# Mamba scan kernel on Trainium2: B's diagonal matrices built in DRAM by scattered 4-byte writes and read back by DMA

**Trace summary.** The page is one execution under the profiler, slowest core; times in us unless marked ns, Lnnn a source line. Parts: engine busy times, 40 slices in busy tenths (PEclk is TensorE's granted clock), DMA queues, the critical chain, the costliest instruction groups (busy, mean ns, idle before and its releaser), DMA issues. The chain is left out here.

```text
span 1057.8 us, 17427 instructions; the slowest of 8 cores (1053.2 to 1057.8 us)
## 1 busy us (share of the span) xinstructions
PE 933.5 (88%) x6894; PEld 729.5 (69%) x6896; DVE 859.3 (81%) x869; ACT 628.9 (59%) x990; POOL 835.9 (79%) x541
## 2 busy tenths in 40 slices
PE   4789999999999999999999999999988986988334
PEld 1567777877787778777877787777877775955212
DVE  3198998889889898989889898988877956667786
ACT  2857765686668665867586668567855511523224
POOL 0498899999999998999899989999999952031611
PEclk9899999999999999999999999999999996998557
DMA  6500170036002501340142015100620027100000
GB/s 148 140 21 1 36 195 2 1 102 180 1 12 76 155 1 31 100 111 1 42 121 80 1 42 157 43 21 2 190 65 11 1 87 219 41 1 1 1 1 20
DMA packets 39872, 65.11 MB, mean 62 GB/s; under 512 B 21616, under 2 KB 28528, under 8 KB 35056
## 3 DMA queue, kind: packets, MB, share of 16 engines
q1 hardware_dynamic: 39792, 64.01, 21.6%
HBM read 60.07 MB, written 3.93 MB: 61 GB/s over the span
## 5 line engine op out<-in xcount | busy, mean ns | idle before, releaser
L1007 POOL TENSOR_TENSOR m_h<-m_h,m_c_b 128x1024 f32<-128x1024 f32 x255 | 596.5, 2367 | 39.2 <-DVE m_h L1114 39.2
L1114 DVE TENSOR_TENSOR_SCAN m_h<-arena,m_bu 128x1024 f32<-128x1024 f32 x256 | 571.3, 2272 | 68.4 <-PE m_bu L493 59.8
L832 ACT ACTIVATE arena<-m_delta,m_a_neg 128x504 f32<-128x504 f32 x512 | 330.5, 706 | 56.3 <-DVE m_h L1114 56.1
L512 PE MATMUL m_y<-m_ident,m_h 128*128 128x128 f32 x2048 | 272.5, 276 | 11.9 <-POOL m_h L1017 10.3
L493 PE MATMUL m_bu<-arena,m_duT 64*128 64x256 f32 x2048 | 267.7, 395 | 17.0 <-DVE m_h L1114 16.7
L512 PEld LDWEIGHTS m_y<-m_ident,m_h 128*128 128x128 f32 x2048 | 227.8, 141 | 79.3 <-issue 71.5
L493 PEld LDWEIGHTS m_bu<-arena,m_duT 64*128 64x128 f32 x2048 | 184.6, 187 | 70.8 <-DVE m_h L1114 32.2
L1036 POOL TENSOR_TENSOR arena<-m_ident,m_xp 128x1024 f32<-128x1024 f32 x32 | 60.9, 1906 | 13.0 <-ACT m_xp L896 13.0
L566 PE MATMUL m_bank_q<-m_w_in,m_xg 128*128 128x128 f32 x512 | 62.6, 275 | 0.3 <-DVE m_sz L1143 0.3
L566 PEld LDWEIGHTS m_bank_q<-m_w_in,m_xg 128*128 128x128 f32 x512 | 59.7, 192 | 0.8 <-DVE m_sz L1143 0.5
L658 PE MATMUL m_bank_q<-m_w_out,m_sz 128*128 128x256 f32 x224 | 53.5, 382 | 0.0
(11 more groups left out here) (324 smaller groups left out, 1139.9 us busy)
## 6 DMA issues: line engine op xcount, KB each, us to landing
m_c_b<-c_scr SPq DMA_DIRECT2D x32, 1024.0 KB, 7.0
m_xg<-in_xT SPq DMA_DIRECT2D x32, 128.0 KB, 3.9
m_xtok<-in_x SPq DMA_DIRECT2D x8, 512.0 KB, 8.8
m_cg<-in_cT SPq DMA_DIRECT2D x8, 512.0 KB, 7.4
w_ternary<-m_tern_w SPq DMA_DIRECT2D x8, 256.0 KB, 4.2
t_w<-w_ternary SPq DMA_DIRECT2D x2, 1024.0 KB, 6.4
m_w_in<-in_w_in SPq DMA_DIRECT2D x2, 512.0 KB, 6.2
m_tern_w<-in_w_fc SPq DMA_DIRECT2D x4, 256.0 KB, 3.5
```

The source lines that it names most:

```text
L512: last = nc.tensor.matmul(tile_of(y[:], 2 * half + b), h[:, s % H_RING, b, n], ident[:], start=(m % 8 == 0 and n == 0 and b == 0), stop=(m ...
L832: nc.scalar.activation(dA[:, block_no % DA_RING, :, n, :, 1:], by_tile(delta[:, k % DELTA_RING, :])[:, :, :, 1:], ACT.Exp, scale=a_neg[:, ...
L1007: nc.gpsimd.tensor_tensor(h[:, s % H_RING], h[:, s % H_RING], c_b[:, nq].rearrange("p n (h b t) -> p h b n t", h=2, t=P)[:, half], ALU.mul ...
L1114: nc.vector.tensor_tensor_scan(h[:, s % H_RING].rearrange("p b n t -> p (b n t)"), dA[:, block_no % DA_RING, half * 2:half * 2 + 2].rearra ...
```

**Old kernel.**

| | before |
|---|---|
| median of 3 runs | 1060.98 us (1060.31 to 1061.38) |
| profiled execution, its own time | 1059.78 us |
| its span on the slowest core | 1057.8 us |
| PE busy | 933.5 us, 88% |
| VectorE (DVE) busy | 859.3 us, 81% |
| ScalarE (ACT) busy | 628.9 us, 59% |
| GpSimd (POOL) busy | 835.9 us, 79% |
| packets of SP's DMA queue | 39792, 64.01 MB, 21.6% of 16 engines |
| spread (L1036) | 32 times, 1906 ns each |

**Task.**

```python
x_dbl = jnp.einsum('bdl,ed->ble', xc, W_x)
dt, Bm, Cm = jnp.split(x_dbl, [DT_RANK, DT_RANK + D_STATE], axis=-1)
delta = jax.nn.softplus(dt_projected + b_dt)
def step(state, inp):
    d_t, b_t, c_t, u_t = inp
    dA = jnp.exp(d_t[..., None] * A)
    state = dA * state + (d_t * u_t)[..., None] * b_t[:, None, :]
    y_t = jnp.einsum('bdn,bn->bd', state, c_t)
    return (state, y_t)
```

**Modification.** Group 0 keeps its four `spread` operations. From group 1 on, B's values are copied by eight DMAs (one for each of 2 batch halves and 4 token tiles, each 64 rows of 16 values of 4 bytes) onto the diagonals of a scratch in DRAM that was zeroed once at the start (four DMAs, from a zeroed tile), and four DMAs read a quarter each (128 rows of 4 runs of 1 KB, 512 KB in all) into the place where `spread` wrote. All are issued by SP. The off-diagonal zeros are never written again. SP's order for a group becomes: C's store, the eight scatters, then quarter 0 of the diagonals, C's quarter 0, quarter 1, C's quarter 1, and later quarters 2 and 3 in the same way.

```diff
+DIAG = QT * NS * SEQ
...
+                sp.wait_ge(h_zero, 1)
+                for nq in range(4):
+                    sp.dma_start(b_scr[0:P * DIAG].rearrange("(p r f) -> r p f", r=4, f=DIAG // 4)[nq],
+                                 h[:, 0].rearrange("p b n t -> p (b n t)")).then_inc(cleared, 16)
+
+                def scatter(g):
+
+                    for b in range(2):
+                        lines = b_scr[b * SEQ * DIAG:b * SEQ * DIAG + SEQ * (DIAG + 1)].rearrange("(p f) -> p f", f=DIAG + 1)[:, 0:DIAG].rearrange(
+                            "p (q n t) -> p q n t", q=QT, t=SEQ)
+                        for tau in range(QT):
+                            sp.dma_start(lines[:, tau, :, 0], b_of[b * SEQ:(b + 1) * SEQ, tau, :], allow_slow_non_contiguous=True).then_inc(scattered, 16)
+
+                def diag_load(g, nq):
+                    at = 4 * g + nq
+                    gone, there = divmod(at - DIAG_RING, 4)
+
+                    sp.wait_ge(bu_ready, SLOTS * gone + 24 + 2 * there + 2)
+                    sp.dma_start(diag[:, at % DIAG_RING].rearrange("p q n t -> p q (n t)"),
+                                 b_scr[0:P * DIAG].rearrange("(p q n t) -> p q (n t)", q=QT, n=NS, t=SEQ)[:, :, nq * QN * SEQ:(nq + 1) * QN * SEQ]).then_inc(diag_in[nq], 16)
...
+                        if g:
+
+                            sp.wait_ge(xp_copied, 2 * g + 2)
+                            if g == 1:
+                                sp.wait_ge(cleared, 64)
+                            if g > 1:
+                                for nq in range(4):
+                                    sp.wait_ge(diag_in[nq], 16 * (g - 1))
+                            scatter(g)
                         sp.wait_ge(c_stored, 32 * g + 32)
                         for nq in range(2):
+                            if g:
+                                if nq == 0:
+                                    sp.wait_ge(scattered, 128 * g)
+                                diag_load(g, nq)
                             if j >= 0:
 
                                 sp.wait_ge(weighed, SLOTS * j + 24 + 2 * nq + 2)
...
                         for nq in range(2, 4):
+                            if g:
+                                diag_load(g, nq)
...
-                        pe.wait_ge(diag_ready, 4 * j + nq + 1)
+                        if j:
+                            pe.wait_ge(diag_in[nq], 16 * j)
+                        else:
+                            pe.wait_ge(diag_ready, nq + 1)
...
-                            act.wait_ge(diag_ready, 4 * g)
+                            if g == 1:
+                                act.wait_ge(diag_ready, 4)
+                            else:
+                                act.wait_ge(scattered, 128 * (g - 1))
...
+                nc.gpsimd.memset(h[:, 0], 0.0).then_inc(h_zero, 1)
...
-                            if m == POOL_DIAG_OWN[3]:
+                            if j == 0 and m == POOL_DIAG_OWN[3]:
                                 spread(j, 3)
...
-                                if m == POOL_DIAG[nq]:
+                                if g == 0 and m == POOL_DIAG[nq]:
                                     spread(g, nq)
...
                         dve.wait_ge(zero_ready, 1)
+                        dve.wait_ge(cleared, 64)
```

More of the change, by code:

```diff
@@ L264, in load_over_states, with mamba @@
         sp.dma_start(self.w_o, self.io["w_o"]).then_inc(self.out_in, 16)
-def mamba(nc, io, x_out, xT_out, c_scr, s_acc, w_dram, hand):
+def mamba(nc, io, x_out, xT_out, c_scr, b_scr, s_acc, w_dram, hand):
     with ExitStack() as ctx:
@@ L334, in mamba @@
             "duT_copied diag_ready")
+        (h_zero, cleared, scattered) = sem("h_zero cleared scattered")
+        diag_in = sem("diag0_in diag1_in diag2_in diag3_in")
         (dA_ready, bu_ready, scanned, weighed, skip_scaled, skip_added, summed, gated, back_ready, back_copied) = sem(
@@ L2438, in decoder @@
     c_scr = dram("c_scr", (NS, GT))
+    b_scr = dram("b_scr", (P * DIAG + SEQ,))
     x1T, x1 = dram("x1T", (DM, OWN)), dram("x1", (OWN, DM))
@@ L2443, in decoder @@
             hand = Handover(nc, ctx, io, x1)
-            mamba(nc, io, x1, x1T, c_scr, s_acc, (w1, w2), hand)
+            mamba(nc, io, x1, x1T, c_scr, b_scr, s_acc, (w1, w2), hand)
             after_scan(nc, io, s_acc, w1, w2, hand, out, out_stored)
```

**Outcome.** The kernel now needs 5.3% more time.

| | before | after |
|---|---|---|
| median | 1061.18 us (4 runs) | 1119.36 us (4 runs) |
| ratio after / before | | 1.0528, 95% interval 1.0488 to 1.0567 |
| spans of the eight cores | 1053.2 to 1057.8 us | 1088.5 to 1112.2 us |

A forecast was written before the change was run, and what follows sets the result against it. It took GpSimd and TensorE to bound the scan together. From 1061 us it took 25 us for spreads moved off GpSimd and added 2 us, expecting at most a little waiting: 1038 us, range 1020 to 1130.

The forecast's parts named there:

- the window of 34 us: On SP's queue: scatter can start at 323 us, TensorE asks for new quarter 0 at about 357, leaving 34 us.
- the gain from the work taken off GpSimd: In the scan: four spreads, 7.6 us, leave GpSimd in each of seven groups, 53 us; 3.5 us per group, 25 us, returns.
- The scatter takes 11 us, or 22 at twice the price.: On the DMA engines: a group's 8192 4-byte packets take 11 us at 21.5 ns each, 22 us at twice that.
- Quarter 0 with C's quarter 0 takes about 9 us more.: Loads after the scatter: diagonals' quarter 0 and C's quarter 0 add about 9 us, which just fits the window.
- Slower by 90 ns a packet: 1176 us.: 4-byte DRAM writes cost about 90 ns: scatter 47 us, first quarters some 20 us late, about 1176 us; slower's chance 0.41.
- the 3 us that the forecast left: Before TensorE needs quarter 0: scatter at twice the price, 22 us, plus about 9 us of loads, just fits 34 us.

**Why the prediction was wrong.**

The main cause of the slowdown is that the next group's diagonals, the first one above all, land too late for TensorE. On SP's queue a chain of eight scatters of 4-byte writes (8192 packets), their landing, and a 512 KB load has replaced one GpSimd operation. In 36 of 56 cases (seven groups on eight cores) TensorE starts on the new group within 0.5 us of the landing of its first quarter, and it idles 41 us a core right before the first uses of the new quarters. That is as much as its idle time in the scan grew against the kernel with the readback alone (64.4 against 23.9 us). With half of the scatters the kernel took 1054.94 us (ratio 0.9930 to the kernel before), with all of them 1119.36 us (1.0528). The same eight scatters without the readback cost nothing (0.9916), nor did the readback without the scatters (0.9928), against 0.9915 with neither. The step of the forecast that failed is the window of 34 us for that chain; it was 25.8 us. A second step was too large, the gain from the work taken off GpSimd: 9 us, not 25.

Point by point:

- **"GpSimd and TensorE bound the time together; 53 us off GpSimd gives 25 us."** Too high. With GpSimd's operations that spread B gone and no DMA in their place the kernel took 1051.84 us, 0.85% or 9 us less. In groups 2 to 6 the period only went from 102.0 to 101.7 us, although GpSimd was busy for 96.6 of 100 us: it then waited 5.2 us more a period for the scan. TensorE, busy for 98 us in both kernels, set the pace, and GpSimd kept up with it. About 7 of the 9 us come from the last group, 96.1 to 89.0 us, where TensorE has less to do. The row that told it stood in the profile before: in a whole period TensorE's transposes waited 0.9 us for GpSimd. An engine that binds makes others wait for it; a busy share near 100% does not show that by itself.
- **"TensorE asks for the new quarter 0 at about 357 us, so the window is 34 us."** This step failed, and it turned the sign. I timed TensorE's slot by GpSimd's slots (a slot is one of the 32 half blocks of a group); but GpSimd runs 8 us behind. In the trace of the kernel before, SP's store of C, then TensorE and GpSimd between 347 and 361 us:

```profile
320.70 1.19 SPq L437 DMA_DIRECT2D c_scr<-m_c_rows  x2
```

```profile
347.78 2.00 PE L493 MATMUL m_bu<-arena,m_duT 64*128 64x256 f32 x16
```

```profile
355.95 4.70 POOL L1007 TENSOR_TENSOR m_h<-m_h,m_c_b 128x1024 f32<-128x1024 f32 x2
360.60 1.43 POOL L1017 TENSOR_TENSOR m_h<-m_skip,m_h 128x256 f32<-128x256 f32 x2
```

  The products of slots 0 and 1 start at 347.8 us on TensorE; GpSimd weighs these slots from 356.0 and adds their skip at 360.6. C's store went out at 320.7 and the first scatter could follow 1.4 us later, so the window was under 26 us here; over all cores and groups of the kernel before it was 25.8 us (median; 19.6 to 30.7). In the kernel after, the time from the first scatter's issue to the landing of quarter 0 was 26.1 us (18.8 to 32.8). That fits into 34 us in every case, and into the real window only in some.
- **"The scatter takes 11 us, or 22 at twice the price."** This held. From the first scatter's issue to the last packet's start 13.6 us passed (median). To the first load's issue it was 18.0 us, because SP then waited for the writes to land. Between the two lie 4.6 us (median; 3.3 to 8.2) with no packet of the scatter starting. The Trainium skill (DMA: Bandwidth & Descriptors, section Anatomy of one DMA — SWDGE (gpsimd) path), which describes DMAs issued by GpSimd, puts most of a DMA's fixed cost of about 2 us into the receipt of the last write, heaviest for HBM. The trace fits that in kind for these DMAs issued by SP, with 4.6 us instead of 2, but it does not show what fills them.
- **"Quarter 0 with C's quarter 0 takes about 9 us more."** About right: quarter 0 landed 6.7 us after its issue (median of 56 cases; 3.9 to 14.6), C's quarter 0 10.8 us after that same issue. With all of the scatters the chain of 26.1 us does not fit into 25.8 us; with half of them it took 16.4 us and did. What had no term is the quarters behind: after the scatters all loads are free to go at once, and in this crowd quarter 2 took 16.8 us to land (9.4 with the readback alone). TensorE started on it right at its landing in 49 of 56 cases, and that is 12.4 of its 41 us.
- **"Slower by 90 ns a packet: 1176 us."** The right side, but not for its reason: it needed a scatter of 47 us. The 4-byte packets took 28 ns each on an engine (median over cores and groups), far from 90. The measured 1119 us lie inside the stated range of 1020 to 1130 us, but its upper end was there for such packets, so this is no support for the working.
- **What was not thought of.** The stall feeds on itself in two ways. TensorE's clock drops to its lower level with a stall: on the slowest core (4) the scan had 58 us at 1.2 GHz, against 3 us on the slowest core (5) before, and 16 matmuls took 3.78 us instead of 2.00. TensorE was busy for 790.7 us in the scan (mean of eight cores), 14.9 us more than with the readback alone. And SP reached C's store late: it waited 43.1 us in six waits for an earlier weight store to land, and 19.9 us before the change (after, then before: us, times, longest):

```profile
SPq L129 <- DMA w_ternary<-m_tern_w: 43.1, 6, 11.6
```

```profile
SPq L129 <- DMA w_ternary<-m_tern_w: 19.9, 6, 4.3
```

  So in some groups the chain began 8 us later (15 us instead of 23 before slot 31). Why that store is slow, while its own core's scatters do not run, was not tested; traffic of the other cores is my guess.

**What to carry to other kernels.**

Take the time at which an operand is needed from the engine that uses it, and not from the slots of another engine in the same schedule: here the two were 8 us apart, more than the 3 us that the forecast left (31 of 34 us). A DMA chain that replaces an operation of an engine has to fit as a whole into the window between its input and its use: issue, packets, landing, and the load with everything else that the queue releases at that moment. And before work is taken off an engine that is 97% busy, look at who waits for it: if nobody does, its time is worth next to nothing (here 0.3 us of a period of 102 for 7.6 us of work).

**What the runs showed of the hardware.**

- The cost of a scatter of 4-byte elements was not proportional to its packets as seen by SP: four DMAs of 1024 packets each were issued in 3.2 us (median), eight in 10.1 us (up to 20.5). A single issue took 0.68 us (median), and up to 6.8 us.
- 8192 writes of 4 bytes to DRAM in some 16 us, on each of eight cores, slowed nothing measurable while no one waited behind them (a period of 101.6 to 101.9 us in groups 2 to 6, both with them behind the readback and with the readback alone).
- TensorE kept the higher clock in groups 2 to 6 of the kernel before, where its longest wait in a period was 0.9 us, and lost it around stalls like the one of 6.4 us, for 3 to 14 us at a time.
